# Causal attention inside a four-part decoder kernel: query blocks in rising order, three stacked copies in DRAM, split parts kept in the result's tile, and a length bound without a square root

## The edit

Six things are done together. The projection stores three stacked copies of q and of k (six DMAs of 512 KB per group in place of four), so that a head's 48 rows are one DMA. The parts lie, in two alternating sets, in the tile `o` that later holds the attention's result, and a set waits for the stores of two groups ago; the first write of the result waits for all stores. The projection no longer ends on a wait for its stores: the loads wait for the groups that they read. The attention goes through query blocks and key tiles in rising order, and loads columns in three chunks (blocks 0-1, 2-3, 4-7), the keys of the first through ScalarE's queue; the loads for the next four heads are 192 KB or 96 KB each and follow the release of columns. The rows of ones and of the shift are split between two queues. The geometric mean of the two largest lengths becomes an arithmetic mean with balanced weights, which needs no root.

```diff
+COPIES = len(Q_PARTS)
+SROWS = COPIES * D
+STORES = 2 * COPIES * 16
...
-        part = [pool.sb(f"part{s}", [P, 2 * CH, GW], F32R) for s in range(2)]
...
                 for g in range(0, G):
                     sp.wait_ge(psQ_free, NB + NB * g + NB)
-                    for s in range(2):
-                        for w in range(2):
+                    for n in range(COPIES):
+                        for w, order in enumerate((Q_PARTS, K_PARTS)):
                             sp.dma_start(
-                                dst[w][s, :, bass.ds(g * GW, GW)].rearrange("(c p) t -> p c t", p=P),
-                                part[s][:, w * CH:(w + 1) * CH, :].bitcast(F32)).then_inc(stored, 16)
-                sp.wait_ge(stored, STORES * G)
+                                stacks[w][n, :, bass.ds(g * GW, GW)].rearrange("(c p) t -> p c t", p=P),
+                                part[g % 2][order[n]][:, w * CH:(w + 1) * CH, :].bitcast(F32)).then_inc(stored[g % 2], 16)
...
-                    dve.wait_ge(stored, g * STORES)
+                    if g >= 2:
+                        dve.wait_ge(stored[g % 2], g // 2 * STORES)
...
-                    act.wait_ge(stored, g * STORES)
+                    if g >= 2:
+                        act.wait_ge(stored[g % 2], g // 2 * STORES)
...
+CHUNKS = ((0, 2), (2, 4), (4, QB))
 SLOT = QUAD * GW
 
 
 def group_units():
 
     units = []
-    for qb in reversed(range(QB)):
+    for qb in range(QB):
         units += [(qb, GT * qb + m) for m in range(GT)]
-        units += [(qb, kt) for kt in reversed(range(GT * qb))]
+        units += [(qb, kt) for kt in range(GT * qb)]
...
-BLOCKS = [(g, qb) for g in range(NG) for qb in reversed(range(QB))]
+BLOCKS = [(g, qb) for g in range(NG) for qb in range(QB)]
...
+        def wait_stored(eng, groups):
+
+            for u in range(2):
+                eng.wait_ge(stored[u], groups // 2 * STORES)
+
+        def shift_rows(eng, s):
+
+            eng.wait_ge(row_ok, 1)
+            for half in HALVES:
+                row = qs[s][half + SROWS:half + SROWS + 1, :].rearrange("o (g t) -> o g t", t=GW)
+                eng.dma_start(row.bitcast(F32), shift_row[:, :].bitcast(F32).unsqueeze(1).to_broadcast([1, G, GW])).then_inc(rows_in, 16)
+
+        def one_rows(eng, s):
+
+            eng.wait_ge(clear, CLEARED)
+            for half in HALVES:
+                rows = ks[s][half + SROWS:half + MROWS, :].rearrange("o (g t) -> o g t", t=GW)
+                eng.dma_start(rows.bitcast(F32), one_row[:, :].unsqueeze(1).to_broadcast([2, G, GW])).then_inc(ones_in, 16)
...
+                if b == 0:
+                    wait_stored(dve, G)
...
-                if fresh and qb == QB - 1 and (kt == GT * qb or kt % GT == GT - 1 and kt < GT * qb):
-                    pe.wait_ge(block_in[kt // GT], BLOCK * (g + 1))
+                first, end = CHUNKS[chunk_of(qb)]
+                if fresh and qb == first and kt == GT * qb:
+                    pe.wait_ge(chunk_in[chunk_of(qb)], 2 * BLOCK * (1 + g * (end - first)))
...
-            for b in range(len(BLOCKS) - QB):
-                g, qb = BLOCKS[b]
-                sp.wait_ge(psS_ok, LAST_STEP[FINAL_UNIT[b]] + 1)
-                load_block(sp, g + 1, qb)
+            for g in range(NG - 1):
+                for qb in range(QB):
+                    b = BLOCKS.index((g, qb))
+                    if qb < QB - 1:
+                        sp.wait_ge(psS_ok, LAST_STEP[FINAL_UNIT[b]] + 1)
+                        load_columns(sp, 0, g + 1, qb, qb + 1, chunk_in[chunk_of(qb)])
+                for kb in range(QB - 1):
+                    sp.wait_ge(psS_ok, LAST_STEP[UNITS.index((g, QB - 1, GT * kb + GT - 1))] + 1)
+                    load_columns(sp, 1, g + 1, kb, kb + 1, chunk_in[chunk_of(kb)])
+                for w in range(2):
+                    load_columns(sp, w, g + 1, QB - 1, QB, chunk_in[-1])
...
-        def load_block(sp, g, qb):
-
-            t0, t1 = qb * GW, (qb + 1) * GW
-            for dst, parts, order in ((ks, kparts, K_PARTS), (qs, qparts, Q_PARTS)):
-                for c in range(QUAD):
-                    h, half = QUAD * g + c, HALVES[c % 2]
-                    for n, part in enumerate(order):
-                        sp.dma_start(dst[c // 2][half + n * D:half + (n + 1) * D, t0:t1].bitcast(F32),
-                                     parts[part, h * D:(h + 1) * D, t0:t1]).then_inc(block_in[qb], 16)
+        def load_columns(sp, w, g, first, end, sem):
+
+            t0, t1 = first * GW, end * GW
+            for c in range(QUAD):
+                h, half = QUAD * g + c, HALVES[c % 2]
+                sp.dma_start((qs, ks)[w][c // 2][half:half + SROWS, t0:t1].bitcast(F32),
+                             stacks[w][:, h * D:(h + 1) * D, t0:t1]).then_inc(sem, 16)
...
-                for qb in reversed(range(QB)):
-                    load_block(sp, 0, qb)
+                wait_stored(sp, CHUNKS[0][1])
+                load_columns(sp, 0, 0, *CHUNKS[0], chunk_in[0])
+                one_rows(sp, 1)
+                shift_rows(sp, 1)
+                for n, (first, end) in list(enumerate(CHUNKS))[1:]:
+                    wait_stored(sp, end)
+                    for w in range(2):
+                        load_columns(sp, w, 0, first, end, chunk_in[n])
...
-                act.wait_ge(clear, CLEARED)
-                for s in range(NSTK):
-                    for half in HALVES:
-                        rows = ks[s][half + SROWS:half + MROWS, :].rearrange("o (g t) -> o g t", t=GW)
-                        nc.scalar.dma_start(rows.bitcast(F32), one_row[:, :].unsqueeze(1).to_broadcast([2, G, GW])).then_inc(ones_in, 16)
-                act.wait_ge(product_ok, 1)
-                nc.scalar.activation(root[:, :], product[:, :], ACT.Sqrt).then_inc(root_ok, 1)
+                wait_stored(act, CHUNKS[0][1])
+                load_columns(act, 1, 0, *CHUNKS[0], chunk_in[0])
+                one_rows(nc.scalar, 0)
...
-                v.tensor_tensor(product[:, :], both[:, 0:1], both[:, 1:2], ALU.mult).then_inc(product_ok, 1)
+                v.tensor_scalar(rest[:, :], both[:, 1:2], 1.0 / (2 * EVEN), None, ALU.mult).then_inc(rest_ok, 1)
+                dve.wait_ge(rest_ok, 1)
+                v.scalar_tensor_tensor(product[:, :], both[:, 0:1], EVEN / 2, rest[:, :], ALU.mult, ALU.add).then_inc(product_ok, 1)
                 dve.wait_ge(product_ok, 1)
-                v.tensor_scalar(bounded[:, :], product[:, :], (LIMIT / SLACK) ** 2, None, ALU.is_le).then_inc(bound_ok, 1)
-                dve.wait_ge(root_ok, 1)
                 v.tensor_scalar(shift_row[:, :].rearrange("o (g t) -> o g t", t=P),
-                                k["ones"][0:1, :].unsqueeze(1).to_broadcast([1, GT, P]), root[:, :], -SLACK,
+                                k["ones"][0:1, :].unsqueeze(1).to_broadcast([1, GT, P]), product[:, :], -SLACK,
                                 ALU.mult, ALU.mult).then_inc(row_ok, 1)
+                v.tensor_scalar(bounded[:, :], product[:, :], LIMIT / SLACK, None, ALU.is_le).then_inc(bound_ok, 1)
...
-    qparts, kparts = (nc.dram_tensor(f"{n}parts_dram", [2, C, T], F32).ap() for n in "qk")
+    stacks = [nc.dram_tensor(f"{n}stack_dram", [COPIES, C, T], F32).ap() for n in "qk"]
...
+                    part = [[o[:, NT // 4 * (2 * u + s):NT // 4 * (2 * u + s + 1), :].rearrange("p (b a) c -> p b (a c)", b=2 * CH).bitcast(F32R)
+                             for s in range(2)] for u in range(2)]
```

More of the change, by code:

```diff
@@ L29 @@
 K_PARTS = [0, 0, 1]
-SROWS = len(Q_PARTS) * D
+COPIES = len(Q_PARTS)
+SROWS = COPIES * D
+STORES = 2 * COPIES * 16
 MROWS = SROWS + 2
@@ L139, in _, with project_qkv @@
             chain.sync()
-def project_qkv(nc, k, x, x_in, loads, wt, wt_dram, qparts, kparts, vall, norms):
+def project_qkv(nc, k, x, x_in, loads, wt, wt_dram, stacks, part, stored, vall, norms):
     with ExitStack() as ctx:
@@ L163, in project_qkv @@
         high_ok, psQ_free = pool.sem("high_ok"), pool.sem("psQ_free")
-        psV_free, stored, ones_ok = pool.sem("psV_free"), pool.sem("stored"), pool.sem("ones_ok")
+        psV_free, ones_ok = pool.sem("psV_free"), pool.sem("ones_ok")
         square_ok, psN_ok, norm_ok = pool.sem("square_ok"), pool.sem("psN_ok"), pool.sem("norm_ok")
@@ L168, in project_qkv @@
         LN_STEPS = 2 * GT + 1
-        STORES = 4 * 16
-        dst = [qparts, kparts]
         with nc.Block() as block:
@@ L219, in split @@
                 def split(g):
-                    dve.wait_ge(stored, g * STORES)
+                    if g >= 2:
+                        dve.wait_ge(stored[g % 2], g // 2 * STORES)
                     for b in range(NB):
                         dve.wait_ge(high_ok, NB * g + b + 1)
-                        nc.vector.scalar_tensor_tensor(part[1][:, b, :], psQ[b][:, :], D ** -0.5 if b < CH else 1.0,
-                                                       part[0][:, b, :].bitcast(F32), ALU.mult, ALU.subtract).then_inc(psQ_free, 1)
```

(61 more changed lines are left out.)

## What the kernel has to compute

```python
qkv = einsum('bte,fe->btf', layernorm(x), in_proj_weight).reshape(b, t, 3, H, D)   # t = 4096, H = 16, D = 16
q = q / sqrt(D)
scores = einsum('bhqd,bhkd->bhqk', q, k)            # float32
attn = softmax(where(causal, scores, -inf))
out = einsum('bhqk,bhkd->bhqd', attn, v)            # then out_proj
```

## Where the time went without the edit

| what | value |
|---|---|
| time, median of 3 (lowest, highest) | 2568.37 us (2567.63, 2568.83) |
| profiled execution | 2565.37 us, its span 2563.6 us |
| busy over the span: PE, ACT, DVE | 88%, 60%, 41% |
| ACT exponents (att_ring, L578) | 1088 instructions, 977.3 us busy, 41.5 us of idle ahead of them |
| PE scores (L634): idle ended by a DMA of att_qs | 37.5 us |
| PE busy from 40 to 80 us | 40.00 of 40 us |
| DMA from 40 to 80 us; from 180 to 200 us | 174 GB/s; about 70 GB/s |
| ACT square root L920 | ran at 118.70 us, after 10.86 us of "issue" |

### Profiler output for the unedited kernel

How to read it: one execution, slowest core, us unless ns; L and a number is a source line. 1 busy time by engine, 2 the same in 40 slices (tenths; PEclk the granted TensorE clock), 3 DMA queues, 4 the chain that set the end, 5 groups by cost and what they waited for, 6 DMA issues and landing times. The chain is left out here.

```text
span 2563.6 us, 37118 instructions
## 1 busy us (share of the span) xinstructions
PE 2267.8 (88%) x14607; PEld 1287.5 (50%) x14607; DVE 1053.4 (41%) x1954; ACT 1529.4 (60%) x2135; POOL 614.8 (24%) x524
## 2 busy tenths in 40 slices
PE   8679999999999999988786779997698999739998
PEld 4412333233332332338574668886355555429997
DVE  5300111011110210126567446654587777465664
ACT  4468999999999999983321145543232222115554
POOL 0000000000000000000334347764244344343443
PEclk9879999999999999999898889999799999859999
DMA  5421011001100100004001046563200000133442
GB/s 203 152 69 32 25 26 38 14 25 32 32 25 14 43 21 1 1 6 156 21 25 66 9 130 158 136 175 45 66 17 17 33 17 17 47 116 71 123 119 30
DMA packets 125134, 150.96 MB, mean 59 GB/s; under 512 B 27704, under 2 KB 89656, under 8 KB 124952
## 3 DMA queue, kind: packets, MB, share of 16 engines
q1 hardware_dynamic: 104848, 120.34, 14.9%
q0 software_dynamic: 19968, 27.96, 6.3%
q10 hardware_dynamic: 136, 0.20, 0.0%
HBM read 98.79 MB, written 49.18 MB: 58 GB/s over the span
## 5 line engine op out<-in xcount | busy, mean ns | idle before, releaser
L578 ACT ACTIVATE att_ring<-att_scores 128x1024 f32<-128x1024 f32 (+1 forms) x1088 | 977.3, 1213 | 41.5 <-PE att_scores L634 41.0
L653 PE MATMUL att_psO<-att_ring,values_vall 128*17 128x512 f32 (+3 forms) x4608 | 568.5, 571 | 0.5 <-DVE att_ring L588 0.5
L634 PE MATMUL att_scores<-att_qs,att_ks 49*128 49x512 f32 (+3 forms) x2304 | 482.6, 469 | 38.1 <-DMA att_qs<-qparts_dram 37.5
L634 PEld LDWEIGHTS att_scores<-att_qs,att_ks 49*128 49x128 f32 x2304 | 207.2, 186 | 577.1 <-ACT att_ring L578 500.5
L588 DVE TENSOR_TENSOR att_ring<-att_ring,const_tri 128x512 f32<-128x512 f32 x128 | 88.4, 691 | 887.2 <-ACT att_ring L578 882.8
L1046 POOL COPY out_os<-first_o 128x1024 f32<-128x1024 f32 x8 | 8.2, 1035 | 1063.3 <-POOLq L899 1035.9
L653 PEld LDWEIGHTS att_psO<-att_ring,values_vall 128*17 128x17 f32 x4608 | 80.0, 96 | 144.8 <-issue 123.2
L2039 POOL TENSOR_TENSOR lin_spread<-lin_qsT,const_head 128x1024 f32<-128x1024 f32 x64 | 120.2, 1900 | 73.0 <-issue 36.5
L2351 PE MATMUL lin_psA<-lin_spread,lin_kexp 128*128 128x512 f32 x256 | 131.5, 641 | 4.8 <-POOL lin_spread L2039 1.2
L1813 POOL DMA_INDIRECT acc_dram<-rt_y,rt_to x64 | 110.7, 1730 | 79.7 <-DVE rt_y L1892 65.1
L44 PE MATMUL moe_psY<-moe_w,moe_hid 128*128 128x256 f32 x960 | 125.8, 286 | 2.2 <-DVE moe_hid L2759 2.2
(11 more groups left out here) (354 smaller groups left out, 3132.0 us busy)
## 6 DMA issues: line engine op xcount, KB each, us to landing
experts_w<-L_ffn_w SPq DMA_DIRECT2D x16, 1024.0 KB, 7.1
att_ks<-kparts_dram SPq DMA_DIRECT2D x384, 32.0 KB, 1.8
att_qs<-qparts_dram SPq DMA_DIRECT2D x384, 32.0 KB, 1.8
qparts_dram<-qkv_part SPq DMA_DIRECT2D x16, 512.0 KB, 3.7
kparts_dram<-qkv_part SPq DMA_DIRECT2D x16, 512.0 KB, 4.4
first_o<-L_ffn_Wg SPq DMA_DIRECT2D x16, 512.0 KB, 3.8
first_o<-L_ffn_Wu SPq DMA_DIRECT2D x16, 512.0 KB, 4.8
first_o<-L_ffn_Wd SPq DMA_DIRECT2D x16, 512.0 KB, 6.3
```

The costliest lines, as they stand in the source:

```text
L578: nc.scalar.activation(dst, src, ACT.Exp).then_inc(p_ok, 1)
L634: ins = t.matmul(scores[step % BUFS][:, c % 2, at:at + width(i)], ks[c // 2][half:half + SROWS + 1, kt * P:(kt + 1) * P], qs[c // 2][half: ...
L653: ins = t.matmul(psO[b % 2][32 * c:32 * c + D + 1, GW - w:], vall[:, kt, QUAD * g + c, :], slot(i)[:, place_of(i, c):place_of(i, c) + w], ...
```

## Expected

ScalarE's exponents were taken to bound the freely running attention, unchanged; gains lay before it: 1 + 9 + 24 = 34 us, 2568.4 - 34 = 2534 us, 8 in 10 between 2523 and 2548.

## Measured

Run time went down by 0.79%.

| what | before | after |
|---|---|---|
| time, median (lowest, highest) of 4 runs | 2568.60 us (2567.63, 2570.81) | 2548.49 us (2547.25, 2549.90) |
| ratio, 95% interval | | 0.9921 [0.9906, 0.9937] |
| first score | 129.91 us | 142.19 us |
| exponents: busy, idle ahead of them | 977.3 us, 41.5 us | 975.8 us, 28.3 us |
| last exponent ends | 1143.45 us | 1127.57 us |

The change gains 20.1 us, 0.8%; forecast were 34, to 2534. The time lies a hair above the range of 2523 to 2548. The attention starts 12.3 us later than before and still ends 15.9 us earlier. (The profiled executions differ by 15.5 us; that of before, 2565.37 us, was quicker than all four of its timed runs.)

The account below looks back on a forecast made before the run.

Parts of the forecast that it names:

- The seam between projection and attention: Between last store and first score: first score at about 121 us instead of 129.91, 9 us gained.
- The start of the attention: From first score to 240 us: rising order leaves no load waited for, 6 of 30 us loss remain, 24 us gained.
- The restart of TensorE after its idle stretch: At the attention's start: TensorE begins at about half clock; with short, masked first blocks, 6 us of loss left.
- The projection: In the stretch before the attention: ScalarE's 12.4 us wait for stores is mostly beside the path, 1 us gained.
- my worst case: Stores slow the projection by 24 us, chunks queue behind, half clock costs 24 us: about 2582 us; slower given 0.03.
- The wait for stores: At the projection's end: dropping it helps bring the first score to about 121, part of the seam's 9 us.
- The root: In the seam: the square root lay beside the loads of q; without it nothing takes their place, no separate size.

## Review

### Why the prediction was right in its sign and wrong in its size

The measured gain is 20.1 us, 2568.60 to 2548.49; 34 were forecast. The main cause of the gain is the rising order of blocks: alone on the kernel before it gave 2544.13 us, ratio 0.9912, against 0.9921 for all six edits, which their intervals do not tell apart. The main cause of the shortfall that a run shows is that the stacked loads run on three of sixteen DMA engines, so that the first score came at 142.19 us and not at 121. With each load split in three, so that all engines took part, the kernel took 2541.03 us: by the medians 7.5 of the missing 14.5 us. The other half is not traced to one cause.

In the traces of the two kernels the terms add up to 16 us gained: 12.3 lost at the start of the stage where 9 gained were forecast, none in the projection where 1 was, 28 behind the first score where 24 were. The two profiled executions differ by 15.5 us; the further 4.6 us between the medians are no wider than the scatter of the kernel before (2565.18 to 2572.26 us over its executions).

**The seam between projection and attention, forecast 9 us gained with a first score at 121: the step that failed.** It lost 12.3 us (129.91 to 142.19). I counted loads, eight in place of dozens, and took it that fewer and larger ones land sooner; I did not count bytes. At the 70 GB/s at which the kernel before loaded its columns the 1.57 MB of the first chunk would already have been 22 us. After the last store the loads moved 78 GB/s at a DMA share (the mean busy share of the sixteen DMA engines) of 0.19 to 0.20, 3/16. At that rate 1.57 MB need 20 of the 25 us between the landing of the last store and the first score. Three tests agree. With each load split in three of 16 rows, same bytes and rows, the share was 1.05, the rate 150 GB/s, the first score at 134.50, and the time 2541.03 us. With the columns halved instead, the rate stayed at 73 to 77 GB/s and the first score at 143.14. With half the bytes ahead of it the first score moved by 9.8 us, 8.5 counted from the first load, where 10 were expected. By the Trainium skill, page "DMA: Bandwidth & Descriptors", section "Why a DMA increments its semaphore by 16 and not by 1", a transfer uses the largest number of engines up to 16 that divides the slowest dimension (of those larger than 1) on both sides. For this load that is 3 (3 copies, 48 partitions) and for a store of 128 partitions 16; the trace agrees, with shares of 0.19 to 0.20 and of 1.02.

The old loads were no faster, about 70 GB/s, but for another reason. The trace of the kernel before:

```profile
139.79 5.51 SPq L693 DMA_DIRECT2D att_ks<-kparts_dram  x12
```

It has 12 loads of 32 KB issued in 5.5 us, and 393 KB in 5.5 us are 71 GB/s. In the kernel with loads of 16 rows, 12 loads of 64 KB took the same 5.51 us to issue, and the rate beside them was 152 GB/s. So the old rate was set by issue. The change traded a limit of issue for one of engines at the same rate, and made the first score wait for two blocks' columns in place of one's. That is why it starts later.

**The start of the attention, forecast 24 us gained: right, somewhat small.** Before, the first block needed keys of all blocks, and from 120 to 240 us ScalarE was busy for only 80.1 us. After, the exponents are 1.5 us shorter in all, and their idle time behind the first one fell from 35.4 us (41.5 less 6.1 ahead of the first) to 8.8 (28.3 less 19.5): 28 us in sum. The loss that was left is 8.8 us where 6 were forecast; the term came out larger because the loss before was 35.4 us and not 30. That and the 12.3 lost make the 15.9 by which the last exponent ends earlier. The restart of TensorE after its idle stretch went as I thought: a granted clock of 0.50 (1.2 GHz) to 154 us, 1.00 (2.4 GHz) from 158. Rising order made the low rate harmless for the rest, since 20 us of blocks 0 and 1 cover the next chunk, but only with the first chunk in two blocks: cut to one, the kernel started at 132.38, waited again for 3.85 and 5.70 us and took 2551.80.

**The projection, forecast 1 us gained:** none was. ScalarE's 12.4 us of waits for stores vanished, yet the last VectorE operation of the projection ended at 109.24 in place of 108.23 us. That 1 us is no loss either: with the old projection untouched and only the order of blocks turned, the same operation ended at 109.42, and with the new one it ended as early as 107.93.

```profile
107.54 0.69 DVE L229 TENSOR_REDUCE first_norms<-qkv_psT 128x1 f32<-128x512 f32 x1 [0.25 <-PE qkv_psT L306]
...
108.55 0.69 DVE L228 TENSOR_REDUCE first_norms<-qkv_psT 128x1 f32<-128x512 f32 x1 [1.99 <-PE qkv_psT L306]
...
108.74 0.68 DVE L229 TENSOR_REDUCE first_norms<-qkv_psT 128x1 f32<-128x512 f32 x1
```

These are its rows before, after, and with the order alone. TensorE was busy for all of 40 to 80 us before and after, so it was right to read that wait as beside the path. With the parts in two sets and half as many stores again, DMA moved 283 in place of 174 GB/s there and slowed nothing, against the 24 us that my worst case gave to it.

**The wait for stores:** taking it away is worth little. Put back on the changed kernel it moved the first score by 2.3 us and the time not measurably (2549.23 us). Part of the estimated 9 us rested on it.

**The root:** no run put it back alone. In both traces TensorE waits for DMAs of q or of the shift row long after the operation that writes the shift row starts (118.93 us before, 114.04 after), so the root had no share that the trace shows. Keeping the parts in the result's tile was not tried by itself either.

### What to carry to other kernels

When a load is made larger by stacking copies, look at which dimension is slowest on each side: a leading 3 confined 192 KB loads to a share of 0.19, and two stretches of the profile, share and GB/s side by side, show that at once. Reorder work so that its first piece needs the least data before making transfers cleverer; here the order alone was worth the whole gain. Before counting loads, divide the bytes that the first piece waits for by a rate that the trace shows. And an earlier start counts only if the next piece arrives in time: 9.8 us of earlier start with a chunk of one block came back as waits and low clock.

### What the runs showed of the hardware

- Sixteen busy engines are not five times three: loads of 16 rows by 4 KB showed a share of 1.05 at 150 GB/s, some 9 GB/s for each engine, where 48-row loads on three engines moved 78 GB/s, 26 each, and the stores 377 GB/s at 1.02. With one queue issuing them the same loads moved 152 GB/s at a share of 0.57. The share says that an engine holds work, not that it is fast. The Trainium skill, page "SBUF — State Buffer", section "Door 1: The DMA port swizzle", makes DMA bandwidth depend on how many of 16 ports the partitions reach, and by its table 16 partitions such as 0 to 15 reach four; no run here separates ports from other causes.
- Issue takes longer behind other transfers. Two shift rows of 16 KB took 5.03 us to issue beside the last stores and 1.82 us later on; four loads of 192 KB took 3.60 us as the first of their stage and 13.95 us behind the first chunk and the rows. Which of the transfers ahead holds the issue up is not shown.
- A start 7.7 us earlier, with loads of 16 rows, let the last exponent end 9.1 us earlier: the attention also lost less behind its first exponent (7.3 us, 15.3 less 8.0, against 8.8).
